# Row sums on ScalarE for the blocks that are not held, and later norms, in a graph layer kernel

## The chip, the cores and the metric

The kernel runs on one core of a Trainium2 chip. The metric is the device time of one execution in microseconds (us); lower is better. The core has five engines that run side by side: TensorE (PE, with its weight loads PEld), VectorE (DVE), ScalarE (ACT), GpSimd (POOL), and SyncE (SP), which issues the DMAs. Each works through its own instructions in order and waits on semaphores for the others.

## The reference

```python
# x: (8192, 128) fp32, adj: (8192, 8192) fp32, lambda_: scalar
lambda_max = 1.0 + relu(lambda_)
alpha = (2.0 * lambda_max - 2.0) / lambda_max
beta = 2.0 / lambda_max
Ak = alpha * I + beta * adj
d = Ak.sum(axis=1) ** -0.5            # 0 where it is infinite
A = d[:, None] * Ak * d[None, :]
z = x + A @ x
out = (z - mean(z)) / sqrt(var(z) + 1e-5)   # over the last axis
```

The row sums of `adj` must be known before a column of it can be multiplied: the kernel multiplies the block (r, c) of `adj` with `d[c] * x[c]`, so it needs the sum of row panel c first.

## The kernel before

**Tiling.** `adj` is cut into 16 x 16 blocks of 512 x 512 fp32 numbers, 1 MB each, laid out in DRAM so that each is one contiguous load; on chip a block lies transposed, with the column of `adj` on partitions, as 128 x 2048 (four pieces k of 512). Seventeen slots hold blocks. Row panel r of the result is a 128 x 512 accumulator: in SBUF (`acc`) for r below 12, in PSUM (`resident`) for the last four.

**Steps.** `Plan` writes out one order of work for all engines. Step t (from -1 to 15) does two things. It sums row t + 1 (`sum`): its blocks (t + 1, 15) down to (t + 1, t + 1) are read from DRAM and added on VectorE to `part` (lines 474 to 484), two additions of 128 x 1024 for each block. The blocks of that row left of the diagonal need no second reading, since a column of ones in x gives their sums along with the products. And it multiplies column t (`mul`) with all 16 rows: blocks below the diagonal are read now for the first time (`below`), those above have been summed already and are either still in their slot (`held`) or are read a second time (`again`). Of the 136 summed blocks 64 are held, 72 read twice, 328 loads of 1 MB in all. `choose` decides which are held: those near the diagonal. At the end of a row's sums come `fold`, `rows` (TensorE sums over partitions), `scale`, a power on GpSimd, and `ready`, which makes `y`, the scaled x of that panel; one product stands between each two of these. `LATER` moves the second reading of the columns 12 to 14 to step 15. Steps 0 to 11 have 16 products each, steps 12 to 14 have 7, 6 and 6, and step 15 has 45.

**Products.** A product is four pieces k, each an fp32 matmul that the chip runs as two passes (`L401`). To save TensorE's time a half of a product (two pieces) can be split: ScalarE copies it to fp32r (`hi`, line 663), VectorE subtracts that from the block (`slot_r`, line 490), and TensorE then makes three single-pass fp32r matmuls for each piece (lines 411, 413, 415). `split_quota` gives the number of halves for a step, from estimates of VectorE's and TensorE's work; it is 0 below step `SPLIT_FROM` (4), and 223 in all. `hi` has four buffers. ScalarE waits with copy n until the product that used copy n - 4 has ended (line 662); the product counts up `multiplied` once, at its last matmul. After a product outside the resident rows VectorE adds the bank to `acc` (`gather`, line 496), two products later.

**Step 15.** Its products go item by item: five single products of held blocks, then nine items (rows 0 to 8) with the blocks of columns 12 to 15, one with three and one with one. Two products behind an item TensorE transposes its panel (`turn`, line 437), four behind VectorE adds it to the own x and takes the statistics (lines 551 to 560), GpSimd turns these into scale and shift (lines 638 to 641), and ScalarE norms five products behind (line 680), then SyncE stores. GpSimd's queue takes the scaling of the own x of item e (line 630) and the norm's scales of item e - 3 in turn. `mv`, `rstd` and `shift` have two buffers, so VectorE, GpSimd and ScalarE also wait for each other there.

Of the kernel before, what the change touches and what calls it, by code (L numbers as in the profile page):

```python
# [6 lines left out]
ACT = mybir.ActivationFunctionType  # L7
F32 = mybir.dt.float32
F32R = mybir.dt.float32r

P = 128
K = 4
# [12 lines left out]
SPLIT_FROM = 4  # L25
# [3 lines left out]
LATER = {12: 15, 13: 15, 14: 15}  # L29
TURN_LAG = 2  # L30
STATS_LAG = 4


class Block:


    def __init__(self, r, c):
        self.r, self.c = r, c
        self.sum_no = None
        self.m = None  # L40
        self.halves = []
        self.slot = self.round = None
        self.after_sum = self.after_product = None
# [10 lines left out]
class Step:  # L54


    def __init__(self, t, np_, kept):
        self.t = t
        row = t + 1
        self.ups = [Block(row, c) for c in range(np_ - 1, t, -1)] if row < np_ else []  # L60
        held, below, again = [], [], []
        for r in range(row if t >= 0 else 0):
            due = [c for c in range(r, t + 1) if (c == t if (r, c) in kept else LATER.get(c, c) == t)]
# [42 lines left out]
class Plan:  # L106
    def __init__(self, np_):
# [4 lines left out]
        for t in range(-1, np_):  # L112
            st = Step(t, np_, kept)
            self.steps.append(st)
            for b in st.ups:
                if (b.r, b.c) in places:
                    kept[(b.r, b.c)] = b
# [16 lines left out]
    def split_quota(self, st):  # L134
# [5 lines left out]
        vector = 0.6 * gathers + 2.4 * len(st.ups) + (5.5 if st.ups else 2.7 * self.np_)  # L140
        tensor = 3.41 * products + (2 if st.ups else 0.64 * self.np_)
        return max(0, min(2 * products, int((tensor - vector) / 1.557)))

    def number(self):
        self.products, self.sums, self.halves, self.loads = [], [], [], []
# [5 lines left out]
        for st in self.steps:  # L151
# [4 lines left out]
            for kind, e in st.order:  # L156
                pos += 1
                if kind == "sum":
                    e.sum_no = len(self.sums)
                    self.sums.append(e)  # L160
                    self.loads.append(e)
                    self.at[e] = self.release[e] = pos
                elif kind == "mul":
# [6 lines left out]
                    for b in e.blocks:  # L170
# [7 lines left out]
                        for h in range(2 - split, 2):  # L178
                            b.halves.append((h, len(self.halves)))
                            self.halves.append(b)  # L180
                        if split:
                            self.split_end[b.c] = b.m + 1
                        if split < 2:
                            self.plain_end[b.c] = b.m + 1
# [18 lines left out]
    def place(self):  # L203
# [9 lines left out]
        for b in self.loads:  # L213
# [6 lines left out]
            if last[s]:  # L220
                if last[s].m is not None:
                    b.after_product = last[s].m + 1
# [7 lines left out]
def gnn_resnorm(nc, x, adj, lam, out):  # L230
# [3 lines left out]
    plan = Plan(NP)  # L234
    final = plan.steps[-1]
# [9 lines left out]
    with ExitStack() as ctx:  # L245
# [17 lines left out]
        neg_half = sb("neg_half", [P, K])  # L263
        ident = sb("ident", [P, P])
# [3 lines left out]
        rs = sb("rs", [P, 5, K])  # L268
        d_all = sb("d_all", [P, NP * K])
# [4 lines left out]
        mv = sb("mv", [P, 2, K, 2])  # L274
        rstd = sb("rstd", [P, 2, K])
        var_eps = sb("var_eps", [P, 2, K])
        shift = sb("shift", [P, 2, K])
        nmean = sb("nmean", [P, 2, K])
# [16 lines left out]
        summed = sem("summed")  # L295
        folded = sem("folded")
# [19 lines left out]
        def adj_block(b):  # L316
            return adj_rows[(b.c * NP + b.r) * P:(b.c * NP + b.r + 1) * P, :]
# [27 lines left out]
        def _(sp):  # L345
# [5 lines left out]
            def load(b):  # L351
                if b.after_sum is not None:
                    sp.wait_ge(summed, b.after_sum)
                if b.after_product is not None:
# [3 lines left out]
            def load_own(e, x):  # L358
                before = plan.epi_before[e // K]
                if before.m is not None:  # L360
                    sp.wait_ge(multiplied, before.m + 1)
# [25 lines left out]
        def _(pe):  # L387
            def product(x, b):
# [10 lines left out]
                for k in plain:  # L399
# [3 lines left out]
                                   skip_group_check=x.resident is not None)  # L403
                for h, n in b.halves:
# [12 lines left out]
                mm.then_inc(multiplied, 1)  # L417
# [39 lines left out]
        def _(dve):  # L457
# [16 lines left out]
            def block_sum(b):  # L474
                src = slots[b.slot][:, :]
                wait_load(dve, b)
                if b.c == LAST:
# [15 lines left out]
            def gather(x):  # L493
                if x.resident is None:
                    dve.wait_ge(multiplied, x.blocks[-1].m + 1)
# [7 lines left out]
            def fold(r):  # L503
                dve.wait_ge(summed, sum(NP - q for q in range(r + 1)))
                ins = nc.vector.tensor_tensor(part[:, :W], part[:, :W], part[:, W:], ALU.add)  # L505
                if r >= 1:
# [6 lines left out]
                    else:  # L513
                        dve.wait_ge(multiplied, x.blocks[-1].m + 1)
# [4 lines left out]
            def scale(r):  # L519
                dve.wait_ge(row_summed, r + 1)  # L520
                link(nc.vector.tensor_scalar(rs[:, 0, :], row_ps[:, 0:K], beta, alpha, ALU.mult, ALU.add))
# [20 lines left out]
            def panel_stats(e):  # L542
# [4 lines left out]
                if e >= 2:  # L547
                    dve.wait_ge(norm_ready, e - 1)
# [169 lines left out]
```

## Time and profile before

| | us |
|---|---|
| median of 3 runs | 1034.01 |
| lowest, highest | 1033.07, 1035.54 |
| profiled execution | 1036.01 |
| its span, first to last instruction | 1034.2 |
| PE busy | 878.0 |
| DVE busy | 772.1 |
| ACT busy | 257.3 |
| POOL busy | 113.7 |

A share of busy time is an average over stages with different limits, so the stages are read apart. Times in rows are microseconds from the start of the span. "[idle before <-releaser]" is the time that the engine stood before the instruction and what ended it. PEclk is the share of full speed that TensorE's clock was granted: 1.00 is 2.4 GHz, 0.5 is 1.2 GHz. GB/s is what the DMA engines moved.

### The profile page before, as it was taken

To read this page: it belongs to the slowest core of one execution; us is meant where nothing else is said; L and a number is where in the kernel's file an instruction comes from. 1 tells how busy PE (TensorE), PEld (TensorE's weight loads), DVE (VectorE), ACT (ScalarE), POOL (GpSimd) and SP (SyncE) were. 2 spreads that over 40 slices of the span, in tenths; PEclk is the share of its full clock that TensorE was granted. 3 is DMA by queue.
4 is the path that set the end of the run, shared out by engine and by line. 5 is a ranking of instruction groups with operands and counts; after the bars stand their busy time and mean duration, and the time that the engine had idled before them with its cause. 6 is when DMAs were issued, how large, how long until landed. Compare 5 with 4: busy or idle time off the path is not lost.

```text
span 1034.2 us, 7911 instructions
## 1 busy us (share of the span) xinstructions
PE 878.0 (85%) x2686; PEld 516.5 (50%) x2686; DVE 772.1 (75%) x994; ACT 257.3 (25%) x292; POOL 113.7 (11%) x121
## 2 busy tenths in 40 slices
PE   0077897897989989999999999898999896888784
PEld 0032332433434545655555666565666564655653
DVE  6875476565766979898989898878787676766665
ACT  0000000000000131313133333333442336454543
POOL 3000000000101000000000000000001045223131
PEclk9999999999999999999999999999899998999897
DMA  9999999999999999999999999788794893777701
GB/s 366 420 420 421 418 420 419 419 421 420 401 420 399 420 405 420 403 413 397 402 389 392 369 369 339 290 323 319 281 344 168 318 368 142 280 287 279 277 11 41
DMA packets 54327, 357.04 MB, mean 345 GB/s; under 512 B 6160, under 2 KB 6160, under 8 KB 12304
## 3 DMA queue, kind: packets, MB, share of 16 engines
q1 hardware_dynamic: 54288, 356.54, 86.7%
q8 instruction: 22, 0.36, 0.1%
q14 instruction: 17, 0.14, 0.0%
HBM read 352.32 MB, written 4.19 MB: 345 GB/s over the span
## 4 chain that ended last, share of the span: by engine, by line
PE 45%; DMA 23%; DVE 19%; issue 5%; POOL 4%; ACT 4%; SPq 0%; ACTq 0%; DVEq 0%; POOLq 0%
DMA slot<-adj_dram 23%; PE prod L401 16%; PE resident L401 9%; DVE part L483 5%; DVE part L484 5%; PE prod L411 4%; PE prod L413 4%; PE prod L415 4%; DVE slot_r L490 3%; PE row_ps L422 2%; ACT hi L663 2%; PE resident L411 2%; PE resident L413 2%; PE resident L415 2%; DVE slot L551 1%
## 5 line engine op out<-in xcount | busy, mean ns | idle before, releaser
L401 PE MATMUL prod<-slot,y 128*128 128x512 f32 x852 | 390.4, 598 | 31.3 <-DMA slot<-adj_dram 26.5
L663 ACT ACTIVATE hi<-slot 128x1024 fp32r<-128x1024 f32 x223 | 229.0, 1053 | 699.6 <-DMA slot<-adj_dram 551.4
L490 DVE TENSOR_TENSOR slot_r<-slot,hi 128x1024 fp32r<-128x1024 f32 x223 | 273.7, 1246 | 82.1 <-ACT hi L663 81.1
L401 PEld LDWEIGHTS prod<-slot,y 128*128 128x128 f32 x852 | 160.6, 191 | 205.2 <-issue 194.4
L411 PE MATMUL prod<-hi,y_hi 128*128 128x512 f32 x342 | 179.2, 524 | 42.9 <-DVE slot_r L490 42.7
L483 DVE TENSOR_TENSOR part<-part,slot 128x1024 f32<-128x1024 f32 x120 | 147.8, 1232 | 82.8 <-DMA slot<-adj_dram 81.0
L401 PE MATMUL resident<-slot,y 128*128 128x512 f32 x304 | 141.3, 599 | 17.6 <-DMA slot<-adj_dram 17.6
L484 DVE TENSOR_TENSOR part<-part,slot 128x1024 f32<-128x1024 f32 x120 | 149.1, 1243 | 4.1
L413 PE MATMUL prod<-slot_r,y_hi 128*128 128x512 f32 x342 | 140.8, 412 | 0.0
L415 PE MATMUL prod<-hi,y_lo 128*128 128x512 f32 x342 | 139.6, 408 | 0.0
L496 DVE TENSOR_TENSOR acc<-acc,prod 128x512 f32<-128x512 f32 x163 | 110.8, 681 | 18.5 <-PE prod L415 11.4
L411 PEld LDWEIGHTS prod<-hi,y_hi 128*128 128x128 f32 x342 | 68.7, 201 | 88.8 <-issue 61.2
L401 PEld LDWEIGHTS resident<-slot,y 128*128 128x128 f32 x304 | 55.7, 190 | 76.3 <-issue 73.8
L413 PEld LDWEIGHTS prod<-slot_r,y_hi 128*128 128x128 f32 x342 | 68.7, 201 | 30.2 <-issue 19.7
L415 PEld LDWEIGHTS prod<-hi,y_lo 128*128 128x128 f32 x342 | 68.2, 200 | 17.0
L624 POOL TENSOR_TENSOR rs<-rs,neg_half 128x4 f32<-128x4 f32 x16 | 16.1, 1009 | 511.8 <-DVE rs L523 511.8
L422 PE MATMUL row_ps<-ones,part 128*128 128x1 f32 x128 | 29.0, 348 | 49.4 <-DVE part L505 49.4
L411 PE MATMUL resident<-hi,y_hi 128*128 128x512 f32 x104 | 54.9, 528 | 3.3 <-DVE slot_r L490 3.3
L422 PEld LDWEIGHTS row_ps<-ones,part 128*128 128x128 f32 x128 | 31.6, 325 | 51.8 <-DVE part L505 49.4
L619 POOL TENSOR_TENSOR xin<-xin 128x508 f32<-128x508 f32 x16 | 25.5, 1595 | 266.3 <-DMA xin<-x_dram 266.2
L680 ACT ACTIVATE slot<-slot,shift,rstd 128x128 f32<-128x128 f32 x64 | 26.4, 482 | 60.7 <-POOL shift L641 60.7
L413 PE MATMUL resident<-slot_r,y_hi 128*128 128x512 f32 x104 | 41.0, 394 | 0.0
(53 smaller groups left out, 316.6 us busy)
## 6 DMA issues: line engine op xcount, KB each, us to landing
slot<-adj_dram SPq DMA_DIRECT2D x328, 1024.0 KB, 10.1
xin<-x_dram SPq DMA_DIRECT2D x16, 256.0 KB, 5.2
slot<-x_dram SPq DMA_DIRECT2D x16, 256.0 KB, 6.5
out_dram<-slot SPq DMA_DIRECT2D x16, 256.0 KB, 5.8
lam_sb<-lam_dram SPq DMA_DIRECT2D x1, 0.5 KB, 3.0
```

Source lines behind the costliest of these rows:

```text
L401: mm = pe.matmul(bank(x), y[:, p, k * D:(k + 1) * D], slots[b.slot][:, k * W:(k + 1) * W], start=(begins and done == 1), stop=(last and do ...
L411: pe.matmul(bank(x), y_hi[:, q, cols], hi_k, start=(begins and done == 1), stop=False, skip_group_check=x.resident is not None)
L413: pe.matmul(bank(x), y_hi[:, q, cols], slots_r[b.slot][:, k * W:(k + 1) * W], start=False, stop=False, skip_group_check=x.resident is not ...
L415: mm = pe.matmul(bank(x), y_lo[:, q, cols], hi_k, start=False, stop=(last and done == K), skip_group_check=x.resident is not None)
L422: mm = pe.matmul(row_ps[:, k:k + 1], part[:, k:W:K], ones[:, :], start=True, stop=True)
L483: link(nc.vector.tensor_tensor(part[:, :], part[:, :], src[:, :HALF], ALU.add))
L484: nc.vector.tensor_tensor(part[:, :], part[:, :], src[:, HALF:], ALU.add).then_inc(summed, 1)
L490: nc.vector.tensor_tensor(slots_r[b.slot][:, cols], slots[b.slot][:, cols], hi[:, n % HI_BUFS, :].bitcast(F32), ALU.subtract).then_inc(lo_ ...
L496: nc.vector.tensor_tensor(panel(x.r), panel(x.r), bank(x), ALU.add).then_inc(gathered, 1)
L619: nc.gpsimd.tensor_tensor(v[:, :, 1:], v[:, :, 1:], v[:, :, 0:1].to_broadcast([P, K, D - 1]), ALU.subtract).then_inc(x_centred, 1)
L663: nc.scalar.activation(hi[:, n % HI_BUFS, :], slots[b.slot][:, h * HALF:(h + 1) * HALF], ACT.Copy).then_inc(hi_ready, 1)
L680: ins = nc.scalar.activation(z[:, k * D:(k + 1) * D], z[:, k * D:(k + 1) * D], ACT.Identity, bias=shift[:, b, k:k + 1], scale=rstd[:, b, k ...
```

## The change

Six things, all through the plan that the engines share.

1. Of each row the blocks that will not be held (72 of 136, called flat) are first read in another layout: a second DRAM array, `flat_dram`, has them with rows of `adj` on partitions. ScalarE copies such a block in place with its accumulator on, so that the sums of rows come out (`flat_sums`), in one instruction, or in two or four where pieces of different rows meet (96 instructions for 72 blocks). VectorE reduces them and adds them at `fold` and `scale`. The flat blocks come first in a row, the held ones, which VectorE still adds, last.
2. `SPLIT_FROM` is 3, and `split_quota` counts fewer sums on VectorE and has a bound by the loads for steps below 8. There are 260 split halves. By step, from step 3: 6, 18, 20, 21, 21, 21, 20, 20, 7, 14, 13, 15, 64; before: 0, 11, 12, 14, 15, 17, 18, 20, 22, 7, 7, 8, 72.
3. `due_step` takes the place of `LATER`: column 11's second reading goes to steps 12 and 13, and of column 12's four blocks to step 14. Steps 11 to 15 have 8, 11, 10, 10 and 41 products, where they had 16, 7, 6, 6 and 45.
4. `multiplied` counts halves: each half of a product signals at its last matmul, and ScalarE's copy n waits for the half that used copy n - 4.
5. Norms run 9 products behind an item (`NORM_LAG`), `mv`, `rstd` and `shift` have a buffer for each item, and VectorE and GpSimd no longer wait there for the norm before. GpSimd first scales all 16 own x, then makes the norm's scales.
6. The additions and multiplications in the norm's scales take a tile in place of a constant. Small tiles are set at the start, and ScalarE waits for that.

```diff
-SPLIT_FROM = 4
+SPLIT_FROM = 3
-LATER = {12: 15, 13: 15, 14: 15}
+NORM_LAG = 9
+LOAD_US = 2.49
+def due_step(r, c, np_):
+    if c == np_ - 5:
+        return np_ - 4 + r % 2
+    if c == np_ - 4 and r < 4:
+        return np_ - 2
+    return c if c < np_ - 4 else np_ - 1
...
+        self.ups = [Block(row, c, (row, c) not in places) for c in range(np_ - 1, t, -1)] if row < np_ else []
+        self.flats = [b for b in self.ups if b.flat]
+        self.sums = [b for b in self.ups if not b.flat]
+        self.ups = self.flats + self.sums
...
-        vector = 0.6 * gathers + 2.4 * len(st.ups) + (5.5 if st.ups else 2.7 * self.np_)
+        loads = len(st.ups) + sum(b.sum_no is None for x in st.items for b in x.blocks)
+        vector = 0.6 * gathers + 2.4 * len(st.sums) + (6.0 if st.ups else 2.7 * self.np_)
         tensor = 3.41 * products + (2 if st.ups else 0.64 * self.np_)
-        return max(0, min(2 * products, int((tensor - vector) / 1.557)))
+        even = int((tensor - vector) / 1.557)
+        if st.t < self.np_ // 2:
+            even = min(even, int((tensor - LOAD_US * loads + 6) / 0.427))
+        return max(0, min(2 * products, even))
...
+                    if k % 2:
+                        mm.then_inc(multiplied, 1)
                 for h, n in b.halves:
...
-                mm.then_inc(multiplied, 1)
+                    mm.then_inc(multiplied, 1)
...
             def fold(r):
-                dve.wait_ge(summed, sum(NP - q for q in range(r + 1)))
+                if flat_of[r]:
+                    dve.wait_ge(flat_summed, flat_from[r] + flat_of[r])
+                    link(nc.vector.tensor_reduce(flat_all[:, :], flat_sum[:, r, :, :], AXIS.X, ALU.add))
+                    nc.vector.tensor_scalar(base[:, :], flat_all[:, :], beta, alpha, ALU.mult, ALU.add)
+                dve.wait_ge(summed, sums_to[r])
...
             def panel_stats(e):
-                if e >= 2:
-                    dve.wait_ge(norm_ready, e - 1)
...
             def norm_scales(e):
                 pool.wait_ge(stats_done, e + 1)
-                if e >= 2:
-                    pool.wait_ge(normed, e - 1)
...
-            for e in range(NP + 3):
-                if e < NP:
-                    scale_own(e)
-                if e >= 3:
-                    norm_scales(e - 3)
+            for e in range(NP):
+                scale_own(e)
+            for e in range(NP):
+                norm_scales(e)
...
                     if n >= HI_BUFS:
-                        act.wait_ge(multiplied, plan.halves[n - HI_BUFS].m + 1)
+                        act.wait_ge(multiplied, plan.halves[n - HI_BUFS])
...
+            def flat_sums(b):
+                wait_load(act, b)
+                for k, j, lo, hi_ in flat_parts(b.piece, flat_of[b.r]):
+                    part_of = slots[b.slot][:, lo:hi_]
+                    ins = nc.scalar.activation(part_of, part_of, ACT.Copy, accum_out=flat_sum[:, b.r, k, j:j + 1])
+                ins.then_inc(flat_summed, 1)
...
-                    if end + STATS_LAG + 1 == q:
+                    if end + NORM_LAG == q:
                         normalise(f)
```

VectorE in step 5, from the `y` of row 5 on; `part` is written by the sums of row 6, `slot_r` by the subtractions of split halves. Before:

```order
277 L538 TENSOR_TENSOR y_lo<-y,y_hi 128x512
278 L480 TENSOR_TENSOR part<-slot 128x1024
279 L496 TENSOR_TENSOR acc<-acc,prod 128x512
280 L483 TENSOR_TENSOR part<-part,slot 128x1024
281 L484 TENSOR_TENSOR part<-part,slot 128x1024
282 L490 TENSOR_TENSOR slot_r<-slot,hi 128x1024
283 L496 TENSOR_TENSOR acc<-acc,prod 128x512
284 L483 TENSOR_TENSOR part<-part,slot 128x1024
285 L484 TENSOR_TENSOR part<-part,slot 128x1024
286 L490 TENSOR_TENSOR slot_r<-slot,hi 128x1024
```

The same place on VectorE in the changed kernel:

```order
168 L604 TENSOR_TENSOR y_lo<-y,y_hi 128x512
169 L548 TENSOR_TENSOR slot_r<-slot,hi 128x1024
170 L554 TENSOR_TENSOR acc<-acc,prod 128x512
171 L548 TENSOR_TENSOR slot_r<-slot,hi 128x1024
172 L554 TENSOR_TENSOR acc<-acc,prod 128x512
173 L548 TENSOR_TENSOR slot_r<-slot,hi 128x1024
174 L554 TENSOR_TENSOR acc<-acc,prod 128x512
175 L548 TENSOR_TENSOR slot_r<-slot,hi 128x1024 x2
```

The additions to `part` are gone from the head of the step (the five held blocks follow at its end), and more subtractions stand there.

ScalarE in step 15: `slot<-resident` copies the four resident panels of the items 1 to 4, `slot<-slot,shift,rstd` is an item's norm. Before:

```order
3 L674 ACTIVATE slot<-resident 128x512
4 L663 ACTIVATE hi<-slot 128x1024
5 L674 ACTIVATE slot<-resident 128x512
6 L663 ACTIVATE hi<-slot 128x1024
7 L674 ACTIVATE slot<-resident 128x512
8 L663 ACTIVATE hi<-slot 128x1024 x2
9 L680 ACTIVATE slot<-slot,shift,rstd 128x128 x4
10 L674 ACTIVATE slot<-resident 128x512
11 L663 ACTIVATE hi<-slot 128x1024 x2
12 L680 ACTIVATE slot<-slot,shift,rstd 128x128 x4
```

ScalarE in the same step of the changed kernel:

```order
88 L745 ACTIVATE slot<-resident 128x512
89 L727 ACTIVATE hi<-slot 128x1024
90 L745 ACTIVATE slot<-resident 128x512
91 L727 ACTIVATE hi<-slot 128x1024
92 L745 ACTIVATE slot<-resident 128x512
93 L727 ACTIVATE hi<-slot 128x1024 x2
94 L745 ACTIVATE slot<-resident 128x512
95 L727 ACTIVATE hi<-slot 128x1024 x7
96 L751 ACTIVATE slot<-slot,shift,rstd 128x128 x4
97 L727 ACTIVATE hi<-slot 128x1024
98 L751 ACTIVATE slot<-slot,shift,rstd 128x128 x4
```

The first norm stands seven copies later, four products, and so do all that follow; the last four norms stand behind the last copy, where three stood.

## Rows read from the trace of the kernel before

**Rows 1.** The page: rate of the DMAs in 40 slices, and the loads.
```profile
GB/s 366 420 420 421 418 420 419 419 421 420 401 420 399 420 405 420 403 413 397 402 389 392 369 369 339 290 323 319 281 344 168 318 368 142 280 287 279 277 11 41
...
slot<-adj_dram SPq DMA_DIRECT2D x328, 1024.0 KB, 10.1
```

**Rows 2.** Busy time of each engine in six stretches; columns in the first line.
```profile
core 0: us, PE busy (x) PEld busy (x) DVE busy (x) ACT busy (x) POOL busy (x), PEclk, DMA share, GB/s
54.70:326.90 272.20, 235.18 (x545) 103.06 (x546) 170.11 (x186) 3.17 (x3) 9.90 (x8) 1.00 1.01 417
326.90:600.90 274.00, 264.16 (x820) 154.68 (x819) 241.57 (x266) 70.17 (x67) 13.92 (x10) 1.00 0.99 399
600.90:707.40 106.50, 103.32 (x349) 66.96 (x348) 90.68 (x102) 39.68 (x38) 5.45 (x4) 0.98 0.89 330
707.40:831.40 124.00, 116.50 (x401) 77.05 (x399) 97.28 (x120) 45.39 (x44) 9.24 (x8) 0.97 0.76 286
831.40:1021.10 189.70, 155.38 (x561) 111.76 (x561) 126.00 (x254) 93.08 (x130) 61.88 (x72) 0.91 0.58 217
1021.10:1034.20 13.10, 1.41 (x9) 1.00 (x7) 5.32 (x25) 3.45 (x9) 3.40 (x8) 0.73 0.16 60
```

**Rows 3.** Waits of PE in 54.7 to 326.9: total us, times, longest.
```profile
PE prod L401 <- DMA slot<-adj_dram: 26.5, 20, 2.2
```

**Rows 4.** Busy time of each engine in the first part of steps 4 to 8.
```profile
326.90:582.00 255.10, 245.26 (x755) 142.50 (x754) 225.99 (x249) 63.48 (x61) 13.92 (x10) 1.00 1.00 404
```

**Rows 5.** Instructions by time, step 15: start us, us, engine, line, operation; POOL, ACT, DVE, PE.
```profile
886.26 1.11 POOL L638 TENSOR_SCALAR nmean<-mv 128x4 f32<-128x4 f32 x1 [10.92 <-DVE mv L560]
...
889.70 0.20 POOL L641 TENSOR_TENSOR shift<-nmean,rstd 128x4 f32<-128x4 f32 x1
...
889.94 1.65 ACT L680 ACTIVATE slot<-slot,shift,rstd 128x128 f32<-128x128 f32 x4 [4.14 <-POOL shift L641]
891.49 3.88 ACT L663 ACTIVATE hi<-slot 128x1024 fp32r<-128x1024 f32 x4
898.61 2.01 ACT L663 ACTIVATE hi<-slot 128x1024 fp32r<-128x1024 f32 x2 [3.23 <-PE prod L415]
...
907.05 1.65 ACT L680 ACTIVATE slot<-slot,shift,rstd 128x128 f32<-128x128 f32 x4 [4.14 <-POOL shift L641]
...
883.74 1.11 DVE L551 SCALAR_TENSOR_TENSOR slot<-row_ps,nbr,slot 128x127 f32<-128x127 f32 x4
...
886.09 2.33 DVE L490 TENSOR_TENSOR slot_r<-slot,hi 128x1024 fp32r<-128x1024 f32 x2
892.57 2.36 DVE L490 TENSOR_TENSOR slot_r<-slot,hi 128x1024 fp32r<-128x1024 f32 x2 [4.15 <-ACT hi L663]
...
893.94 0.77 PE L411 MATMUL prod<-hi,y_hi 128*128 128x512 f32 x1 [3.40 <-DVE slot_r L490]
```

**Rows 6.** Matmuls of PE by time: a product with one half split, one with both.
```profile
600.67 0.39 PE L415 MATMUL prod<-hi,y_lo 128*128 128x512 f32 x1
600.90 1.88 PE L401 MATMUL prod<-slot,y 128*128 128x512 f32 x4
...
604.00 0.59 PE L401 MATMUL prod<-slot,y 128*128 128x512 f32 x1
...
805.23 0.40 PE L411 MATMUL resident<-hi,y_hi 128*128 128x512 f32 x1
...
807.78 0.40 PE L415 MATMUL resident<-hi,y_lo 128*128 128x512 f32 x1
```

**Rows 7.** Groups of instructions: busy us, mean ns of one, then idle time before them.
```profile
L663 ACT ACTIVATE hi<-slot 128x1024 fp32r<-128x1024 f32 x223 | 229.0, 1053 | 699.6 <-DMA slot<-adj_dram 551.4
...
L483 DVE TENSOR_TENSOR part<-part,slot 128x1024 f32<-128x1024 f32 x120 | 147.8, 1232 | 82.8 <-DMA slot<-adj_dram 81.0
```

**Rows 8.** The start of step 15, by time: PE, POOL, DVE.
```profile
832.96 3.67 PE L401 MATMUL prod<-slot,y 128*128 128x512 f32 x8 [1.45 <-issue]
...
831.57 5.99 POOL L630 TENSOR_TENSOR slot<-slot,own 128x512 f32<-128x512 f32 x4 [4.23 <-DVEq L584]
...
832.78 3.88 DVE L490 TENSOR_TENSOR slot_r<-slot,hi 128x1024 fp32r<-128x1024 f32 x2
```

More of the change, by code:

```diff
@@ L54, with __init__ @@
 class Step:
-    def __init__(self, t, np_, kept):
+    def __init__(self, t, np_, kept, places):
         self.t = t
         row = t + 1
-        self.ups = [Block(row, c) for c in range(np_ - 1, t, -1)] if row < np_ else []
+        self.ups = [Block(row, c, (row, c) not in places) for c in range(np_ - 1, t, -1)] if row < np_ else []
+        self.flats = [b for b in self.ups if b.flat]
+        for j, b in enumerate(self.flats):
+            b.piece = j
+        self.sums = [b for b in self.ups if not b.flat]
+        if self.sums:
+            self.sums[0].opens = True
+        self.ups = self.flats + self.sums
         held, below, again = [], [], []
         for r in range(row if t >= 0 else 0):
-            due = [c for c in range(r, t + 1) if (c == t if (r, c) in kept else LATER.get(c, c) == t)]
+            due = [c for c in range(r, t + 1) if (c if (r, c) in kept else due_step(r, c, np_)) == t]
             if due:
@@ L227, in place, with flat_parts, gnn_resnorm @@
             last[s] = b
-def gnn_resnorm(nc, x, adj, lam, out):
+def flat_parts(j, n):
+    run, parts = n * W, []
+    lo, end = j * K * W, (j + 1) * K * W
+    while lo < end:
+        k = lo // run
+        hi = min((k + 1) * run, end)
+        parts.append((k, lo // (K * W) - k * run // (K * W), lo - j * K * W, hi - j * K * W))
+        lo = hi
+    return parts
+def gnn_resnorm(nc, x, adj, flat, lam, out):
     N = x.shape[0]
@@ L234, in gnn_resnorm @@
     plan = Plan(NP)
+    flat_of = {st.t + 1: len(st.flats) for st in plan.steps}
+    flat_from = {r: sum(flat_of[q] for q in range(r)) for r in flat_of}
+    PARTS = max((p[1] + 1 for r, n in flat_of.items() for j in range(n) for p in flat_parts(j, n)), default=1)
+    sums_to = {st.t + 1: sum(len(v.sums) for v in plan.steps if v.t <= st.t) for st in plan.steps}
     final = plan.steps[-1]
@@ L316, in adj_block @@
         def adj_block(b):
+            if b.flat:
+                return flat[flat_from[b.r] + b.piece]
             return adj_rows[(b.c * NP + b.r) * P:(b.c * NP + b.r + 1) * P, :]
@@ L708 @@
     blocks = adj.reshape(NP, W, NP, P, K).transpose(2, 0, 3, 4, 1).reshape(NP, NP, P, K * W)
+    flats = []
+    for st in Plan(NP).steps:
+        if st.flats:
+            rows = adj[(st.t + 1) * W:(st.t + 2) * W].reshape(P, K, NP, W)[:, :, [b.c for b in st.flats], :]
+            flats.append(rows.reshape(P, len(st.flats), K * W).transpose(1, 0, 2))
     arrays = {"x_dram": np.ascontiguousarray(x), "adj_dram": np.ascontiguousarray(blocks),
+              "flat_dram": np.ascontiguousarray(np.concatenate(flats)),
               "lam_dram": np.ascontiguousarray(lam.reshape(1, 1))}
```

102 lines of the change are left out of this document (64 added, 38 removed).

## The prediction

> **What bounds the kernel now.** I read the slices of the page first, then the busy times in six stretches, then the waits, then the instructions of the last stretch in order of time. In the slices [rows 1] the reader is to see a kernel that is bound by its loads in the first third and by TensorE later: the rate stands at or near 420 GB/s, never above 421, for some 18 slices of 25.9 us, and falls then. A load of 1024 KB takes 2.50 us at 420 GB/s. The stretches [rows 2] cut the execution at the first product of steps 4, 9, 11, at the end of step 14, and at the end of the last product. I call them A (54.7 to 326.9), B (to 600.9), C (to 707.4), D (to 831.4), E (to 1021.1) and F, the tail of 13.1 us. In A the DMA engines are full and TensorE idles 37.0 of 272.2 us, 26.5 of it in one group of waits for loads [rows 3]. In B both are full: TensorE idles 9.8 of 274.0 us, and up to 582.0 the rate is 404 GB/s [rows 4]. In C and D TensorE is the bound, with 3.2 and 7.5 us idle. In E it idles 34.3 of 189.7 us and its mean granted clock is 0.91; there are two levels, so 18% of the time ran at half, which costs another 0.09 x 189.7 = 17.1 us. That is the one place where much time lies open.
>
> Why E idles is in [rows 5], one item of four blocks. VectorE ends the statistics of an earlier item at 886.2, GpSimd takes four small operations in a row, the first 1.11 us, the last 0.20, until 889.9, and ScalarE has stood since 885.8 at the head of its queue, waiting for them: 4.14 us. Behind that wait are the copies to hi (four in 3.88 us from 891.49); VectorE's subtraction waits 4.15 us for the first of them, TensorE 3.40 us for that. The same sequence returns at 907.05, 17.1 us later. The nine four-block items of E carry nearly all of its idle time, and the clock falls to half behind such pauses.
>
> **Prices.** A product with one split half takes 604.00 - 600.90 = 3.10 us, one with both halves split 12 matmuls, 807.78 - 805.23 + 0.23 = 2.78 us [rows 6]. So a split half saves 0.32 us of TensorE, and a plain product takes 3.42. Two subtractions in a row take 2.33 us on VectorE, 1.17 each [rows 5]; a block's sum takes 2 x 1.23 = 2.46 [rows 7].
>
> **The sums of 72 blocks go to ScalarE.** That takes 72 x 2.46 = 177 us from VectorE. The trace has no activation of 2048 columns and none with an accumulator. The nearest rows: 1024 columns take 1.05 us [rows 7], four in a row 3.88 [rows 5], so 2048 columns lie between 1.94 (nothing for the accumulator) and 3 x 1.05 = 3.2 us (a whole further instruction for its result). I take 2.1, near the lower end, since most is streaming. ScalarE has room: in step 5, 5 such sums (10.5 us) and 20 copies (19.4) fill 30 of 53 us. In step -1, 11 sums come one behind the other with the loads, which land 2.5 us apart; at 2.1 they keep up, and at 3.2 row 0 would be 11 x 0.7 = 8 us late, part of which A gives back, as VectorE has only five sums left. The DMA count stays 328 and each is still 1 MB, so A keeps its 272.2 us and the head its 54.7. VectorE's three added small operations per row take under 1 us of its freed time.
> A rule of the Trainium skill speaks against this part: ScalarE: Activation LUTs, in its rules for kernel authors, gives additions to VectorE and not to ScalarE. By the timing on that page (186 ns and 0.833 ns per column with immediates) 2048 columns would be 1.89 us, as an estimate, against VectorE's measured 2.46; its rule is about bf16 copies with one source, and this trace's fp32 sums with two sources don't show that advantage.
>
> **Splits.** The freed VectorE pays for more halves: steps 3 to 8 have 6, 18, 20, 21, 21, 21 where they had 0, 11, 12, 14, 15, 17. In B that is 32 more, 10.2 us of TensorE. The loads cap it: at 420 GB/s the 255.1 us to 582.0 would shrink by 255.1 x (1 - 404/420) = 9.7 us [rows 4]. Bounds 0 and 9.7; I take 8, as the middle of each step, where two loads go to one product, keeps its waits. VectorE's load there stays as it was: 8 more subtractions (9.4 us) for 5 sums fewer (12.4) in step 5.
> C has two more halves, 0.6 us. Its idle 3.2 and clock (0.02 x 106.5 = 2.1) come from copies that wait for a buffer of hi. Signals by halves free that buffer one half earlier, about 1.4 us. I take back 2.9 of these 5.3: C = 103.
>
> **D and E exchange products.** D gets 39 for 35 and 49 halves for 44: 4 x 3.42 - 5 x 0.32 = +12.1. Now D at full clock and without idle is 124.0 - 7.5 - 0.03 x 124.0 = 112.8, so 124.9, and with 4 for remaining pauses 129. The filler products stand behind each `ready`, so the wait of 1.45 us for the last y [rows 8] goes.
> E without idle and at full clock is 189.7 - 34.3 - 17.1 = 138.3. It loses 4 products and 8 halves: -13.7 + 2.6 gives 127.2.
>
> **Norms 9 products behind.** The stall of [rows 5] needs ScalarE to stand at an item's norm one product after VectorE's statistics. At 9 behind, the norm's scales are ready four products earlier, some 11 us against GpSimd's 3.7, and ScalarE finds them. What is late next? VectorE: 64 subtractions x 1.17 + 16 statistics x 2.4 (883.74 to 886.17) + 12 gathers x 0.65 = 121 us, of which some 8 lie in the tail, for 127 of TensorE. That is 89%, so short waits remain. GpSimd now runs all 16 scalings at once: four took 5.99 us, and beside them two subtractions took 3.88 instead of 2.33 [rows 8]. Spread over 24 us near the end of D that is some 6 us of VectorE's time, about as much as before but in one piece; the five single products at the head of E (few halves) cover most. I add 7 us for all of it: E = 134. The last four norms now stand behind the last copy; their scales are long there but for the last two, so F stays 13.1, whose chain (gather, transposes, statistics, scales, norm, store) is the same.
> The skill's page SBUF — State Buffer, in its terms, has the shared port pair of VectorE and GpSimd as exclusive for a whole instruction, the loser blocked fully. By that each scaling would block VectorE for its 1.04 us or more, 17 us in one piece instead of 6, and E would be some 5 us longer. The trace's 1.55 us lost beside four scalings is less than that.
>
> **Signals by halves.** A signal costs TensorE nothing that [rows 6] show: behind the last matmul of a product, which carries one now, the next starts as soon as behind the others (600.67 to 600.90 is 0.23). Bounds 0 and, were each extra signal to expose the 0.16 us between a matmul's 0.39 and its pitch, 256 x 0.16 = 41 us; I take 0.
>
> **Sum.** 326.9 + 266 + 103 + 129 + 134 + 13.1 = 972.0 us of span. The profiled execution took 1036.0 with a span of 1034.2, and the median is 1034.0, so the median stands 0.2 below the span: 972.
>
> **Rivals.**
> (1) The stall of E stays under another name, because the copies to hi wait for their four buffers, or VectorE stands in its statistics, whatever ScalarE's norms do. For: ScalarE also waits in E for products, 3.23 us at 898.61 [rows 5]. Against: each pause of TensorE follows a wait for the scales. E would keep its 51.4 us of loss in proportion, 41/45, so 127 + 47 = 174: 1012 us.
> (2) The front gives nothing: loads and the waits in mid-step hold A to C at 707.4, so 11 us more: 983.
> (3) Everything closes, TensorE never pauses behind step 8, and B gains its 9.7: 326.9 + 264 + 101 + 125 + 127 + 12.5 = 956.
> (4) Slower than before: ScalarE's sums are dear. In steps 0 to 3 one summed block meets ScalarE every 5.0 us (two loads of 2.5), and in step -1 every 2.5. If a sum took 6 us, step -1 would be 20 us late, steps 0 to 3 some 10 each, and steps 4 and 5, with their copies, 12: 72 us, more than the 62 gained, and the time would be about 1044. It decides from some 5.8 us, nearly three times the row's 1.94.
>
> **Chances.** Forecast (958 to 990, with rival 2 within it) 0.80, of which rival 2 0.10; rival (1), whole or half, 0.12; rival (3) 0.06; rival (4) 0.02. The range must reach the half of rival (1), 972 + 24 = 996, and to rival (3) at its lower end: 956 to 996. A measurement of this kernel can tell about 0.2% from no change. Faster 0.97, within 0.2% 0.01, slower 0.02.
>
> **What would show it.** In the changed profile: A and the head as long as now, with the load rate near 420 GB/s; B near 266 us; ScalarE's summing activations near 2 us; in E no long waits of ScalarE for the scales, TensorE idle under 10 us and a mean clock above 0.96; F near 13 us. Wrong would be a wait of TensorE for subtractions that returns with each item, an accumulator above 3 us, or a load rate that falls in A.

## The result, and the profile after

| | before | changed |
|---|---|---|
| median, us | 1034.78 (4 runs) | 993.07 (4 runs, 991.18 to 995.53) |
| ratio, 95% interval | | 0.9593 [0.9575, 0.9612] |
| profiled execution, span | 1036.01, 1034.2 | 991.68, 989.9 |

The forecast was 972 us, with a range of 956 to 996. The direction and the range hold; the gain was 41.7 us where 62 were forecast. The same six stretches as in [rows 2], cut at the same products, of the changed kernel:

```profile
core 0: us, PE busy (x) PEld busy (x) DVE busy (x) ACT busy (x) POOL busy (x), PEclk, DMA share, GB/s
54.70:327.20 272.50, 232.98 (x557) 104.53 (x556) 90.15 (x128) 80.80 (x94) 9.02 (x8) 1.00 1.01 417
327.20:604.40 277.20, 258.07 (x884) 167.95 (x883) 222.91 (x262) 151.86 (x177) 12.82 (x10) 0.99 0.98 394
604.40:710.80 106.40, 102.33 (x353) 67.68 (x352) 89.94 (x104) 42.35 (x40) 4.35 (x4) 0.98 0.88 331
710.80:843.00 132.20, 126.55 (x443) 83.49 (x441) 106.91 (x131) 50.53 (x48) 9.18 (x9) 1.00 0.78 292
843.00:977.00 134.00, 128.07 (x513) 92.53 (x513) 117.86 (x245) 87.17 (x122) 74.15 (x72) 1.00 0.72 284
977.00:989.90 12.90, 1.41 (x9) 1.00 (x7) 5.31 (x25) 3.30 (x8) 3.12 (x8) 0.71 0.16 61
```

| stretch | before | forecast | after |
|---|---|---|---|
| A, with the head | 326.9 | 326.9 | 327.2 |
| B, steps 4 to 8 | 274.0 | 266 | 277.2 |
| C, steps 9 and 10 | 106.5 | 103 | 106.4 |
| D, steps 11 to 14 | 124.0 | 129 | 132.2 |
| E, step 15 | 189.7 | 134 | 134.0 |
| F, tail | 13.1 | 13.1 | 12.9 |

The span is 17.9 us longer than the forecast's (989.9 for 972): 11.2 in B, which grew, 3.4 in C and 3.2 in D. In B TensorE has 19.1 us without work (277.20 - 258.07) where [rows 2] have 9.8. What it waits for in B, total us, times, longest, in the kernel before:

```profile
PE resident L401 <- DMA slot<-adj_dram: 4.9, 4, 1.5
PE resident L411 <- DVE slot_r L490: 2.5, 5, 0.9
PE prod L411 <- DVE slot_r L490: 2.4, 4, 0.8
```

and in the changed one:

```profile
PE resident L469 <- DVE slot_r L548: 13.7, 9, 3.7
PE prod L469 <- DVE slot_r L548: 2.6, 5, 1.0
PE resident L457 <- DMA slot<-adj_dram: 2.1, 2, 1.1
PE prod L457 <- DMA slot<-adj_dram: 0.6, 1, 0.6
```

The waits for loads went from 4.9 to 2.7 us, those for subtractions from 4.9 to 16.3. The longest kind, by time, at product (12, 6) of the changed kernel, ScalarE, VectorE and TensorE:

```profile
468.46 2.00 ACT L727 ACTIVATE hi<-slot 128x1024 fp32r<-128x1024 f32 x2 [3.94 <-DMA slot<-adj_dram]
...
469.55 2.36 DVE L548 TENSOR_TENSOR slot_r<-slot,hi 128x1024 fp32r<-128x1024 f32 x2 [0.77 <-ACT hi L727]
...
470.92 0.76 PE L469 MATMUL resident<-hi,y_hi 128*128 128x512 f32 x1 [3.42 <-DVE slot_r L548]
471.48 0.63 PE L471 MATMUL resident<-slot_r,y_hi 128*128 128x512 f32 x1
```

The load lands at 468.4 and ScalarE starts at once; TensorE gets its first split half 2.5 us later, and this product has no plain half with which to fill them. Behind the pause of 3.42 us matmuls take 0.63 us in place of 0.40: the clock is at half (0.99 as the mean of B).

In E the stall of [rows 5] is gone. The largest waits now, from its first product on (843.9 to 977.0):

```profile
POOL var_eps L703 <- DVE mv L624: 55.9, 12, 6.9
ACT hi L727 <- PE prod L473: 29.0, 35, 4.2
ACT slot L745 <- PE resident L473: 14.0, 4, 9.4
DVE slot_r L548 <- ACT hi L727: 11.1, 11, 4.0
...
PE prod L469 <- DVE slot_r L548: 5.0, 5, 1.6
ACT slot L751 <- POOL shift L706: 4.9, 1, 4.9
```

One wait of ScalarE for `shift` is left, 4.9 us; it ends at 975.3, behind the last copy, where it holds up no product. TensorE idles 5.9 of 134.0 us at a mean clock of 1.00. The accumulator's price stands in the groups of ScalarE, with columns as in [rows 7].

```profile
L734 ACT ACTIVATE slot<-slot 128x2048 f32<-128x2048 f32 x50 | 95.5, 1909 | 174.9 <-DMA slot<-flat_dram 174.8
...
L734 ACT ACTIVATION_READ_ACCUMULATOR slot<-slot 128x1 f32 x96 | 17.9, 186 | 0.0
```

### The profile page after: what moved, and what is told of

It reads as the page before. It is cut to its first block, busy times and chain, and to the rows that moved or that the text cites. A ratio compares the mean times of both kernels' runs of the same rounds, so it can differ in the third digit from the quotient of the medians.

```text
span 989.9 us, 8187 instructions
## 1 busy us (share of the span) xinstructions
PE 852.6 (86%) x2760; PEld 519.8 (53%) x2760; DVE 647.4 (65%) x915; ACT 443.6 (45%) x521; POOL 121.8 (12%) x124
## 4 chain that ended last, share of the span: by engine, by line
PE 53%; DMA 24%; DVE 15%; issue 3%; ACT 3%; SPq 1%; POOL 0%; ACTq 0%; POOLq 0%; DVEq 0%
DMA slot<-adj_dram 19%; PE prod L457 16%; PE resident L457 9%; PE prod L469 7%; PE prod L471 6%; PE prod L473 6%; DMA slot<-flat_dram 5%; DVE slot_r L548 5%; DVE part L542 3%; DVE part L541 3%; PE row_ps L480 3%; PE resident L469 2%; PE resident L471 2%; PE resident L473 2%; ACT slot L734 1%
## 5 line engine op out<-in xcount | busy, mean ns | idle before, releaser
L727 ACT ACTIVATE hi<-slot 128x1024 fp32r<-128x1024 f32 x260 | 270.5, 1055 | 311.4 <-DMA slot<-adj_dram 151.3
L548 DVE TENSOR_TENSOR slot_r<-slot,hi 128x1024 fp32r<-128x1024 f32 x260 | 317.3, 1245 | 74.1 <-ACT hi L727 73.3
L457 PE MATMUL prod<-slot,y 128*128 128x512 f32 x720 | 331.4, 598 | 32.1 <-DMA slot<-adj_dram 27.6
L734 ACT ACTIVATE slot<-slot 128x2048 f32<-128x2048 f32 (+3 forms) x96 | 141.8, 1478 | 198.7 <-DMA slot<-flat_dram 198.4
L457 PEld LDWEIGHTS prod<-slot,y 128*128 128x128 f32 x720 | 134.8, 191 | 177.3 <-issue 167.9
L469 PE MATMUL prod<-hi,y_hi 128*128 128x512 f32 x408 | 196.8, 482 | 14.9 <-DVE slot_r L548 14.6
L471 PE MATMUL prod<-slot_r,y_hi 128*128 128x512 f32 x408 | 160.9, 394 | 0.0
L473 PE MATMUL prod<-hi,y_lo 128*128 128x512 f32 x408 | 160.0, 392 | 0.0
L469 PEld LDWEIGHTS prod<-hi,y_hi 128*128 128x128 f32 x408 | 77.2, 189 | 59.7 <-issue 34.3
L471 PEld LDWEIGHTS prod<-slot_r,y_hi 128*128 128x128 f32 x408 | 77.1, 189 | 31.7 <-issue 19.1
L541 DVE TENSOR_TENSOR part<-part,slot 128x1024 f32<-128x1024 f32 x48 | 59.2, 1234 | 40.1 <-DMA slot<-adj_dram 39.6
L542 DVE TENSOR_TENSOR part<-part,slot 128x1024 f32<-128x1024 f32 x48 | 58.8, 1225 | 1.6
L538 DVE TENSOR_TENSOR part<-slot 128x1024 f32<-128x1024 f32 x16 | 20.5, 1279 | 58.4 <-DMA slot<-adj_dram 58.3
```

The costliest lines, as they stand in the source:

```text
L457: mm = pe.matmul(bank(x), y[:, p, k * D:(k + 1) * D], slots[b.slot][:, k * W:(k + 1) * W], start=(begins and done == 1), stop=(last and do ...
L469: pe.matmul(bank(x), y_hi[:, q, cols], hi_k, start=(begins and done == 1), stop=False, skip_group_check=x.resident is not None)
L471: pe.matmul(bank(x), y_hi[:, q, cols], slots_r[b.slot][:, k * W:(k + 1) * W], start=False, stop=False, skip_group_check=x.resident is not ...
L473: mm = pe.matmul(bank(x), y_lo[:, q, cols], hi_k, start=False, stop=(last and done == K), skip_group_check=x.resident is not None)
L541: link(nc.vector.tensor_tensor(part[:, :], part[:, :], src[:, :HALF], ALU.add))
L542: nc.vector.tensor_tensor(part[:, :], part[:, :], src[:, HALF:], ALU.add).then_inc(summed, 1)
```

## The experiments

All ratios are to the kernel before, on the same chip. Times are medians. The theory at the start: step 15 is the norm's doing, and B is gated by loads in the middle of each step (the gate: the stretch in which a product is read just as its load lands), where doubly split products add a copy and a subtraction to each load. The rivals: the buffers and finer signals cured step 15; TensorE's work counts in B, and ScalarE's new sums stand in front of its copies.

**Norms 5 behind again.**

```diff
-NORM_LAG = 9
+NORM_LAG = 5
```

> The changed kernel with the norms 5 products behind an item again; all else stays. Theory (the stall of step 15 was ScalarE standing at the norm for its scales): TensorE pauses again with each four-block item, its clock falls again, step 15 (134.0 us in the changed kernel) grows by 30 to 45 us, the time is 1022 to 1038 us. Rival (the extra buffers and the finer signals had cured the stall anyway): within 5 us of the changed kernel's 993.

1022.63 us, 0.9881 [0.9859, 0.9903]: 29.6 us slower than the changed kernel. Its step 15 from the first product on (133.0 us in the changed kernel), and the main waits there:

```profile
843.90:1008.10 164.20, 136.63 (x513) 96.40 (x514) 116.77 (x243) 85.48 (x122) 58.64 (x71) 0.96 0.59 229
```

```profile
POOL var_eps L703 <- DVE mv L624: 101.8, 12, 11.6
ACT slot L751 <- POOL shift L706: 58.8, 12, 6.6
DVE slot_r L548 <- ACT hi L727: 43.5, 13, 4.0
...
PE prod L469 <- DVE slot_r L548: 27.4, 14, 4.9
```

Every link of the chain of waits is back, with all buffers and signals of the change in place. The theory holds at its lower edge; the rival, a cure by the buffers and signals alone, falls. But the chain is shorter than it was. The norms of the four-block items:

```profile
899.46 1.65 ACT L751 ACTIVATE slot<-slot,shift,rstd 128x128 f32<-128x128 f32 x4 [5.32 <-POOL shift L706]
911.51 1.65 ACT L751 ACTIVATE slot<-slot,shift,rstd 128x128 f32<-128x128 f32 x4 [5.32 <-POOL shift L706]
...
964.51 1.65 ACT L751 ACTIVATE slot<-slot,shift,rstd 128x128 f32<-128x128 f32 x4 [4.88 <-POOL shift L706]
979.62 1.65 ACT L751 ACTIVATE slot<-slot,shift,rstd 128x128 f32<-128x128 f32 x4 [3.51 <-POOL shift L706]
```

They come 12 to 15 us apart, where most came 17.1 apart in the kernel before. Idle time and clock cost step 15 27.6 + 0.04 x 164.2 = 34 us here; the kernel before lost 51.4 with 45 products, in proportion 47 with 41. So some 13 us of the stall went with something other than the lag. Which of the other parts did it, the buffers, GpSimd's order or another, no run shows.

**The norms alone**, on the kernel before: part 5 of the change and nothing else.

```diff
-mv = sb("mv", [P, 2, K, 2])
+mv = sb("mv", [P, NP, K, 2])         # rstd and shift alike
...
-                if e >= 2:
-                    dve.wait_ge(norm_ready, e - 1)
...
-                if e >= 2:
-                    pool.wait_ge(normed, e - 1)
...
-                    if end + STATS_LAG + 1 == q:
+                    if end + NORM_LAG == q:
```

> The kernel before, with only the norms 9 products behind, a buffer for each item, and GpSimd's new order. Theory (the stall of step 15 is the norm alone): step 15 falls from 188.2 us to 148 or less, tail as it was, the time is 992 to 1000 us; nothing changes ahead of step 15. Rival (copies to hi wait for whole products in step 15 too, so the finer signals are needed as well): only half of it, 1010 us or more.

990.1 us, 0.9571 [0.9544, 0.9599]: 1.9 us below the expected range, and no slower than the whole change. Step 15 with its 45 products, from the first of them on:

```profile
830.90:974.70 143.80, 139.01 (x560) 101.56 (x561) 124.77 (x251) 93.16 (x130) 71.67 (x71) 1.00 0.73 278
```

It went from 188.2 (832.9 to 1021.1) to 143.8 us. One part of the change, with its lag, its buffers and GpSimd's new order, has all of the gain, and the other parts together give nothing that can be told. The next runs take these apart.

**Old splits in steps 3 to 8.**

```diff
-        if st.t < SPLIT_FROM:
-            return 0
+        if st.t < 9:
+            return {4: 11, 5: 12, 6: 14, 7: 15, 8: 17}.get(st.t, 0)
```

> Steps 3 to 8 get the split halves of the kernel before (0, 11, 12, 14, 15, 17), 38 fewer than the changed kernel; the sums stay on ScalarE. Theory (a cycle of loads and slots bounds B, not TensorE's work): A and B together stay within 4 us of the changed kernel's 549.7 us, near 546 as before. Rival (TensorE's work counts in B, but ScalarE's sums took the gain): A and B together grow by 10 us or more.

984.79 us, 0.9512 [0.9491, 0.9533]: 8.3 us faster than the changed kernel, with 38 fewer split halves and so 12 us more work for TensorE. Its B, and TensorE's waits in it:

```profile
326.70:599.00 272.30, 263.53 (x819) 154.68 (x818) 188.59 (x230) 121.35 (x146) 11.48 (x10) 1.00 0.99 401
```

```profile
PE resident L457 <- DMA slot<-adj_dram: 5.9, 6, 1.3
PE resident L469 <- DVE slot_r L548: 2.8, 4, 0.8
```

A and B together are 544.3 us, 5.4 less than the changed kernel's 549.7; "within 4" was missed, on the side away from the rival. The extra splits of the change cost time.

**At most one split half for a product in steps 0 to 8.**

```diff
                             split = done * quota // free - (done - 1) * quota // free
+                            if st.t < 9:
+                                split = min(split, 1)
```

> In steps 0 to 8 no product has more than one split half (239 halves in all in place of 260, 21 fewer in B); all else stays. Theory (B is gated by loads in mid-step, and a product split in both halves at that gate makes TensorE wait for a copy and a subtraction, 3.4 and 3.7 us twice, with the clock down behind it): the long pauses go, B (277.2 us) shrinks by 3 to 8 us though TensorE has 6.7 us more work. Rival (more splits are worth their 0.32 us everywhere in B): B grows by 4 to 7 us.

986.67 us, 0.9533 [0.9512, 0.9554], B 272.9 us:

```profile
327.20:600.10 272.90, 261.57 (x841) 158.17 (x841) 201.36 (x241) 131.23 (x156) 12.94 (x10) 1.00 1.00 401
```

21 halves fewer, 4.3 us less in B, as the theory has it: it is the doubly split products that cost.

**Doubly split products last.**

```diff
-                            split = done * quota // free - (done - 1) * quota // free
+                            if st.t < 9 and quota > free:
+                                split = 1 + (done > 2 * free - quota)
+                            else:
+                                split = done * quota // free - (done - 1) * quota // free
```

> The same 260 halves, but in steps 4 to 8 the products with both halves split are the last ones of the step, behind the load gate. Theory (the place of the doubly split products makes the pauses): B 277.2 us shrinks by 5 to 10 us, time 983 to 989 us. Rival (ScalarE's sums delay its copies): the pauses stay, B within 2 us.

992.37 us, 0.9586 [0.9561, 0.9612]: a miss, no faster than the changed kernel within the intervals. B is 3.2 us shorter (274.0) and C 2.7 longer (109.1, clock 0.97). One of the "last four" of step 5 is product (13, 5), which still waits for its load, and there the pause stood again:

```profile
425.69 0.47 PE L472 MATMUL resident<-hi,y_hi 128*128 128x512 f32 x1 [3.95 <-DVE slot_r L551]
```

The clock is at half for 3.4 us behind it. So the pause goes with the place, and I had counted (13, 5) to the wrong side.

**Flat blocks loaded and summed by half.**

```diff
+                cols = slice(0, HALF if b.flat else K * W)
-                sp.dma_start(slots[b.slot][:, :], adj_block(b)).then_inc(slot_loaded[b.slot], 16)
+                sp.dma_start(slots[b.slot][:, cols], adj_block(b)[:, cols]).then_inc(slot_loaded[b.slot], 16)
...
```

> The changed kernel, but each flat block is loaded and summed only in its first half (0.5 MB in place of 1 MB, 72 times, 36 MB fewer in all); the part left out is the second half of these sums. Work of TensorE and VectorE is the same. Theory (A and B are gated by loads): the front, to the end of step 8 (604.4 us), shrinks by 50 to 80 us, B from 277.2 to 262 or less, and the extra splits show their worth then. Rival (in B TensorE waits for copies and subtractions whatever the loads): B stays within 5 us.

933.16 us, 0.9013 [0.8974, 0.9051], for a kernel that leaves out the second half of every flat block's sum. The end of step 8 comes at 547.3 us instead of 604.4, but nearly all of it is won ahead of step 4 (277.9 instead of 327.2). B, and TensorE's waits in it:

```profile
277.90:547.30 269.40, 254.29 (x883) 167.81 (x882) 221.78 (x261) 128.94 (x154) 10.57 (x10) 0.99 0.92 363
```

```profile
PE resident L470 <- DVE slot_r L549: 13.7, 8, 3.8
PE resident L458 <- DMA slot<-adj_dram: 1.3, 2, 1.1
```

B shrinks by 7.8 us only, between both expectations. The load rate is 363 GB/s, far from full, and the 13.7 us of waits for subtractions in the resident products are all there. So with these 260 halves the mean rate of loads isn't what holds B. Late in a step held sums and products alternate, each with a full load of its own, and a product there starts a copy and a subtraction after its landing, as fast as the other loads may be.

**Plain products at the gate.**

```diff
+                            if 4 <= st.t < 9:
+                                down = b.c == st.t and b.r > b.c
+                                split = 0 if down and b.r in (12, 13) else 1
+                                if (down and b.r > 13) or e in st.again:
+                                    split = 2
```

> In steps 4 to 8: no split half in the products with rows 12 and 13, which wait for their loads, both halves in those behind them, one in those ahead (252 halves in all). Theory (splits only pay where TensorE has no load to wait for): B is shorter than with the old splits (272.3 us), by 1 to 6 us, and the time 978 to 984 us. Rival (the loads set B whatever is split where): B within 1.5 us of 272.3, time near 985. If the waits for subtractions move to the doubly split products: slower than 987.

986.59 us, 0.9529 [0.9505, 0.9553]: faster than the changed kernel by 6.5 us with only 8 halves fewer, but not than the old splits. B ran from 327.1 to 597.4, 270.3 us, 2.0 under the old splits, as the theory had it; step 9, with a doubly split product behind a pause of 2.81 us and half clock after it, gave that back. The time that was expected, 978 to 984 us, was missed.

**The same, with steps 3, 9 and 10 mended.**

```diff
-SPLIT_FROM = 3
+SPLIT_FROM = 4
...
+                            elif st.t in (9, 10):
+                                split = 1 + (done > 2 * free - quota)
```

> Steps 4 to 8 as in the run with plain products at the gate, step 3 without split halves, and the doubly split products of steps 9 and 10 at the end of the step (246 halves). Theory (a split product that waits for its load is what costs, anywhere): the front to the end of step 10 is 703 to 705 us, the time 981 to 984.5 us, the shortest so far (984.8 with the old splits). Rival (loads and slots set the front, and splits neither help nor harm once they are off the gate): 984 to 987.

984.64 us, 0.9521 [0.9496, 0.9547]. The front behaves as the theory says, 703.0 us at the end of step 10 (C 103.9 us, clock 1.00), and it is the shortest front of all runs that sum whole blocks:

```profile
326.80:599.10 272.30, 258.55 (x867) 162.45 (x866) 214.95 (x253) 141.93 (x169) 10.22 (x10) 1.00 0.99 401
599.10:703.00 103.90, 101.29 (x354) 66.57 (x353) 91.83 (x106) 42.86 (x41) 4.38 (x4) 1.00 0.91 339
703.00:838.50 135.50, 128.95 (x443) 84.61 (x442) 107.52 (x133) 50.52 (x48) 9.97 (x10) 0.97 0.76 288
```

D then lost more to its clock (0.97). The time is that of the old splits (984.79), so the better front isn't shown in it; it lies just outside the theory's 981 to 984.5 and inside the rival's 984 to 987. B is 272.3 us here and there, with 5.0 us less of busy TensorE here: splits that harm nothing still don't shorten B. The rows have a reason for the rival. The DMA share of B (the mean busy share of the DMA engines) is 0.98 to 1.00 in the kernel before and in every run above that sums whole blocks, and share times length is 268 to 273 us each time (0.99 x 274.0, 0.98 x 277.2, 0.99 x 270.3, 1.00 x 272.9). That the DMA engines' own work is the floor of B, once no split stands at the gate, is argued from this; no run has fewer loads and mended splits together.

**One signal for a product.**

```diff
-                            self.halves.append(2 * b.m + h + 1)
+                            self.halves.append(2 * b.m + 2)
...
-                    if k % 2:
-                        mm.then_inc(multiplied, 1)
...
-                    mm.then_inc(multiplied, 1)
+                mm.then_inc(multiplied, 2)
```

> The changed kernel with one signal for each product again (it counts by two at the last matmul), so that a copy waits for the whole product that used its buffer. Theory: copies come up to 1.4 us later where both halves are split; step 15 grows by 3 to 12 us, B and C by 2 to 6 us. Rival (the signals are worth nothing): within 2 us of 993.

994.57 us, 0.9606 [0.9581, 0.9631]; step 15 133.9 us instead of 133.0, B 278.3 instead of 277.2. The intervals overlap: the signals by halves are worth nothing that can be told, 1 us at most in step 15. Where the theory had 3 to 12, it fell.

**All sums on VectorE, with the old splits.**

```diff
-        self.ups = [Block(row, c, (row, c) not in places) for c in range(np_ - 1, t, -1)] if row < np_ else []
+        self.ups = [Block(row, c, False) for c in range(np_ - 1, t, -1)] if row < np_ else []
...
```

> All 136 sums on VectorE in the old layout, with the old splits in steps 3 to 8; the rest is the changed kernel. Beside the run with the old splits (984.8) it gives the worth of ScalarE's sums alone. Theory (VectorE is not the bound in the front): slower than 984.8 by 1 to 4 us. Rival (ScalarE's sums carry more than their share because VectorE's waits vanish): slower by 8 us or more.

989.49 us, 0.9568 [0.9554, 0.9582]. Against 984.79 with the sums on ScalarE that is 4.7 us: ScalarE's sums have some worth of their own, a little more than expected. In the profiles steps 0 to 10 end at 707.3 and 704.9.

**All sums on VectorE, with the changed kernel's splits.** The same edit, without the old splits.

> All 136 sums on VectorE, with the changed kernel's 260 halves. Theory (the extra splits need the freed VectorE: in steps 4 to 8 they add 32 x 1.17 = 37 us to its 242 of 274): B grows from 277.2 us to 290 or more, the time is 1003 to 1020 us. Rival (VectorE has the room anyway): within 4 us of 993.

1008.52 us, 0.9754 [0.9739, 0.9768]. B, and TensorE's waits in it, counted up to 618 us:

```profile
326.90:621.10 294.20, 262.61 (x884) 169.95 (x883) 274.22 (x297) 106.18 (x102) 13.74 (x10) 0.98 0.93 372
```

```profile
PE prod L471 <- DVE slot_r L550: 16.2, 12, 2.6
PE resident L471 <- DVE slot_r L550: 15.2, 9, 3.4
```

VectorE is full (274.2 of 294.2 us). The sums on ScalarE do make room for the splits, 15.4 us of it; but these splits were not worth having.

**The old steps for the second readings.**

```diff
-    if c == np_ - 5:
-        return np_ - 4 + r % 2
-    if c == np_ - 4 and r < 4:
-        return np_ - 2
```

> The changed kernel with the second readings at the steps of the kernel before (16, 7, 6, 6 and 45 products in steps 11 to 15; the plan gives 21, 6, 6, 8, 72 halves). Theory (the exchange between D and E only fills the wait for the last y and y of steps 12 to 14): 1 to 5 us slower than 993. Rival (it is worth nothing, since the same products run somewhere): within 1 us; or it helps, since step 15 was short of VectorE: over 6 us slower.

997.28 us, 0.9645 [0.9621, 0.9670], 4.2 us slower. D and E, from the first product of step 11, take 269.3 us, those of the changed kernel 266.2. The theory's 1 to 5 holds for the time. Its cause isn't shown: D ran at a mean clock of 0.97 here and at 1.00 in the changed kernel, and 0.03 x 124.9 = 3.7 us is more than the whole difference of 3.1.

## Why the prediction was right, and where it was not

**The stall of step 15: right in mechanism and in E's total.** E came out at 134.0 us for 134. The price was read from one round of [rows 5] and the totals of [rows 2]: 34.3 us of idle time, 17.1 of clock. The norms alone won 44.4 us of it with all 45 products, and the four products and eight halves fewer won 10.8 (143.8 to 133.0), for 11.1 worked out. The prediction gave the whole stall to the lag; the run with the lag of 5 shows it worth 29.6 us of the time, and some 13 us of the stall gone without it.

**The step that failed: "The loads cap it ... Bounds 0 and 9.7; I take 8".** It forecast 266 us for B, which took 277.2. It took the mean rate of loads as the cap and anything below as free for splits to win, and its lower bound was 0. TensorE's own work did fall as priced: 277.2 less 19.1 idle and about 3.4 for the clock is 254.7, for 254 worked out. But B grew by 3.2 us. Each step has a stretch in which a product is read just as its load lands; a split there puts 2.5 us of copy and subtraction between landing and matmul, and with both halves split nothing covers them. The runs show it four ways: the old splits (8.3 us faster), one half at most (6.4), plain products at the gate (6.5), and half the flat loads, which leave the waits where they were. The excluded side was the true one: a loss. The lower bound of zero had no row behind it, and the remark that the middle of each step "keeps its waits" was the place to ask what a split does to a product there. The upper bound was weak too: it compared rates of 404 and 420 GB/s, but [rows 4] have a DMA share of 1.00 beside the 404, so the DMA engines were as good as full at that rate.

**C, 103 for 106.4.** I took 2.9 us back for the finer signals. They are worth nothing measured, and C still has a pause of 1.50 us at 615.37 and one of 2.57 in step 10, with half clock behind it (0.98 as the mean of C):

```profile
659.82 1.06 ACT L727 ACTIVATE hi<-slot 128x1024 fp32r<-128x1024 f32 x1 [2.04 <-PE prod L473]
...
664.78 1.21 DVE L541 TENSOR_TENSOR part<-part,slot 128x1024 f32<-128x1024 f32 x1
666.02 1.22 DVE L542 TENSOR_TENSOR part<-part,slot 128x1024 f32<-128x1024 f32 x1
667.16 2.35 DVE L548 TENSOR_TENSOR slot_r<-slot,hi 128x1024 fp32r<-128x1024 f32 x2
...
668.53 0.77 PE L469 MATMUL prod<-hi,y_hi 128*128 128x512 f32 x1 [2.57 <-DVE slot_r L548]
```

The two subtractions at 667.16 are the 131st and 132nd, and the copy that starts at 659.82 is the 132nd: ScalarE had both copies ready by 660.9, and the subtractions stood in VectorE's queue behind additions to `part`. The kernel before has the same pause (2.56 us at 665.05) in the same order. So the premise that C's pauses come from copies that wait for a buffer of hi failed for this one, and the finer signals could not help it.

**D, 129 for 132.2.** I allowed 4 us for pauses over 124.9. TensorE's work was 126.55 us, and its idle time 5.65 (132.20 - 126.55), 2.18 of it a wait for a load at the head of step 14 that I had not priced. That the wait for the last y would go was right in kind: 0.83 is left of 1.45.

**ScalarE's sums.** 2.1 us was taken for a block in one piece; it is 1.909 + 0.186. The separate instruction for the accumulator is short, so the upper bound of 3.2 and rival (4) were far off. The streaming part agrees with the 1.89 us that is an estimate from the Trainium skill, ScalarE: Activation LUTs, What ACT_TABLE_LOAD costs. The Trainium skill's rule for additions, to VectorE, in Rules for kernel authors of the same page, would have kept the sums there and given up the 4.7 us measured with the old splits.

**GpSimd's scalings** came at the head of E, not near the end of D as I had it, since VectorE makes `own` only behind its last subtractions. The loss beside them was like that of [rows 8] (two subtractions 3.76 us), not a full block.

**The rivals and the range.** (2), a front that gives nothing, is the one that came, and worse than its 983: A to C end at 710.8 for its 707.4. (1), (3) and (4) did not. The sum was right in its largest change, that of E, and wrong in the sign of the change in B. That 993 lies in the range is in part luck: it is outside the 958 to 990 to which the chances gave 0.80, and the upper end of 996 was there for half of rival (1), not for a loss in B. The 20 us of rival (4) for step -1 are less than its own numbers give, 11 x (6 - 2.5) = 38.5 before anything is made up; at 1.909 + 0.186 us nothing hangs on it.

## What to carry to other kernels

Follow the chain of one pause to the instruction at the head of an in-order queue, before anything is rebalanced: norms moved four products back, with their buffers and GpSimd's order, were worth 44.7 us, the move by itself 29.6, and the other edits together nothing. Work that makes an engine's job shorter but lengthens the way from load to use belongs only where the load has landed long before. And when several edits come in one change, run each alone: here the best were the norms, the sums on ScalarE and the later readings with the old splits, 984.8 us.

## What the runs showed of the hardware that was not expected

An activation with an accumulator is two instructions here, the second of 186 ns in the mean of 96, behind activations of 512 to 2048 columns. A pause of TensorE of 3.42 us was followed by half clock, seen as 0.63 us for a matmul of 0.40. The clock does not follow from the pause alone: in step 10 the kernel before paused for 2.56 us and ran at half behind it (0.63 us for a matmul at 665.05), while the kernel with the norms alone paused for 2.55 us and its matmul behind that took 0.47 (mean clock of C 1.00). GpSimd's four-element operations took 1.11, 1.07, 1.04 and 0.20 us in [rows 5], which made 3.6 us of the norm's chain; in the changed kernel the operation on `var_eps` took 1.09 us behind most waits and 0.20 at 973.54, behind a wait of 6.12 us. What decides between the two is open.
